# State-space layer with routed experts: step size kept in PSUM, skip and output additions on GpSimd, a fourth tile weighed there

## The chip, the cores and the metric

One core of a Trainium2 chip runs the whole program. The metric is the device time of the program in microseconds (us), lower is better. The engines are TensorE (PE in the profile; its weight loads are PEld), VectorE (DVE), ScalarE (ACT), GpSimd (POOL) and SyncE (SP), which issues the DMAs. Each has its own instruction queue and works it in order; they meet by semaphores.

## The reference

A layer norm with modulation, a selective state-space scan, a residual, a second layer norm, and a mixture of eight experts (two chosen per token) with a shared expert, and a second residual. x is (4, 1024, 128), float32.

```python
h = _layernorm(x) * (1 + ca) + sa
# attention part: causal conv of 4 taps and silu -> xc; 16 states
dt = softplus(xc @ x_proj_dt_w.T @ dt_proj_w.T + dt_proj_b)
h_t = exp(dt_t * A) * h_(t-1) + dt_t * B_t * xc_t
y_t = sum_n(h_t * C_t) + D_param * xc_t
x = x + ga * y
h = _layernorm(x) * (1 + cb) + sb
# experts: silu((h @ w1 + b1) * (h @ w3 + b3)) @ w2 + b2, top 2 of 8 by softmax scores
y = einsum("te,ted->td", rw, oe)
x = x + gb * (y + shared_expert(h))
```

## The kernel before

The 4096 tokens are cut into NCH = 8 chunks of CH = 512 tokens, two for each batch row. In most stages features lie on the partitions and 512 tokens along the free axis, so a tile is 128 x 512 float32, and one PSUM bank. Of the eight banks, `misc` serves the convolution, the projections, the step size and the output in turn; `x2_bank` collects the first residual; `y_bank` collects the experts' output; `r_bank` holds the routing weight of one tile.

The program is a static schedule. Each engine has a loop over t from 0 to END, 32 steps (HALF) to a stage c; h is the step within it. In stage c the scan of chunk c runs: at even h VectorE forms the input of one of 16 states (L1157) and scans it (L1168), and at odd h GpSimd multiplies the state with C (`product`, L556 and L561) and adds it to the sum of its group (L565). Beside it run the preparation of chunk c + 1 (normalise, transpose, convolve, step size, decays) and the head and experts of the chunks before. The tables at the top (PREP, SCAN, HEAD, Z_AT, S_AT, G_AT and their LATE and LAST forms for the last two chunks) name the step at which each piece is issued; within one step the order is that of the loop body. The constant FAST = 6: chunks 0 to 5 use the ordinary tables.

The pieces that matter here:

- Step size dt of the next chunk, a softplus. ScalarE: `softplus_ends` (L658, L662), `softplus_exp` (L666, L668, the latter 1 + e into `one_e` in SBUF), `softplus_log` (L673, with table loads for Ln and Exp around it). VectorE: `step_miss` (L1080), `step_size` (L1087, into `misc`), `step_sum` (L1095, into `dt_sb`), `scan_input` (L1101, dt times xc into `u_bank`). GpSimd: `step_base` (L569). Then ScalarE computes 16 decays (L681) from `dt_sb`.
- First residual. `residual_start` puts x into `x2_bank` by an identity matmul (L953) and adds D * ga * xc by four transposing products with `gate_diag[:, 1]` (L955); `residual_add` adds the five groups of states (L964) through `gate_diag[:, 0]`. The last group signals `x2_ready`; VectorE takes the moments (L1049, L1056), GpSimd the norm tail (L506 to L522), ScalarE normalises (L620).
- Experts. 13 tiles a chunk, the first two shared. Per tile q: six matmuls (`experts_in`), u3 on ScalarE (L689), the product on VectorE (`hidden`, L1177), the silu on ScalarE (L705), for routed tiles the weighing by `r_bank` on VectorE (`weigh`, L1186), and the output matmul into `y_bank` (L942). For q in POOLED = (5, 7, 9) of chunks below FAST ScalarE copies the weights to `r_sb` (`save_weights`, L712) and GpSimd weighs (L581), because GpSimd does not read PSUM here.
- Output. `last_eviction` (L749) scales `y_bank` into `v2`; TensorE's `output` adds x2 by an identity matmul and transposes v2 by four fp32 products into `misc` (L973, L975); ScalarE copies it out (L754) and SyncE stores it.

In the profile line L856 is `add_transposed` and L851 `tok_to_feat`, helpers of several callers; float32 matmuls show as two records each, transposes as one.

Of the kernel before, what the change touches and what calls it, by code (L numbers as in the profile page):

```python
# [59 lines left out]
Z_AT = (15, 17, 19, 21, 24, 26, 27, 30, 32, 35, 38, 42, 44)  # L60
S_AT = (19, 18, 21, 35, 33, 37, 36, 38, 45, 46, 46, 49, 47)
G_AT = (29, 27, 35, 37, 39, 41, 44, 45, 47, 49, 52, 53, 55)

Z_LATE = (15, 15, 17, 19, 23, 25, 27, 30, 31, 32, 35, 36, 39)
S_LATE = (14, 20, 18, 26, 22, 29, 30, 37, 31, 37, 35, 37, 40)
G_LATE = (25, 26, 31, 32, 33, 34, 35, 36, 37, 38, 39, 41, 41)
Z_LAST = (18, 18, 19, 21, 23, 24, 24, 27, 28, 29, 30, 31, 36)
S_LAST = (17, 17, 18, 21, 23, 24, 26, 28, 28, 33, 29, 35, 38)
# [17 lines left out]
LATE = dict(route_exp=24, route_1=25, route_2=25, route_3=26, route_5=27, route_t=29, route_out=29, weight=30,
            bias=30, out_1=43, out_sum=43, out_2=53)
LAST_HEAD = dict(route_exp=14, route_1=13, route_2=13, route_3=16, route_5=18, route_t=19, route_out=21, weight=21,
                 bias=20, out_1=39, out_sum=38, out_2=40)
# [1233 lines left out]
```

## Time and profile before

| | |
|---|---|
| median of three runs | 527.5 us (527.45 to 530.47) |
| the profiled execution | 530.1 us, its span 528.3 us |
| TensorE busy | 462.1 us, 87% of the span |
| VectorE busy | 432.6 us, 82% |
| ScalarE busy | 363.8 us, 69% |
| GpSimd busy | 359.0 us, 68% |
| granted TensorE clock, mean | 0.948 |
| DMA | 75.26 MB, 142 GB/s |

The busy times are sums over the whole span; the scans of the eight chunks start at about 30, 73, 123, 179, 236, 293, 349 and 405 us, the last ends near 457 us, and the experts of the last chunks follow alone. GpSimd is done by then, VectorE and ScalarE are half idle, and TensorE is busy to the end. So shares over the span mix stretches with different limits, and the rows are best read stage by stage. DMA moves the rows of B and C to all partitions and keeps ahead of the engines.

### The profile page before, as it was taken

How to read it: one execution, taken by the hardware profiler on the slowest of the kernel's cores; microseconds unless marked ns; L12 is line 12 of the kernel's file. 1: busy time of each engine (PE TensorE's matmuls, PEld its weight loads, DVE VectorE, ACT ScalarE, POOL GpSimd, SP SyncE). 2: the span in 40 equal slices, each digit the busy share in tenths (PEclk: the TensorE clock that was granted, in tenths of full speed). 3: DMA queues.
4: the chain of work that ended last, by engine and by line, in shares of the span. 5: the costliest groups of instructions: out<-in, count | busy, mean ns of one | idle time of the engine just before them, and what ended most of it. 6: DMA issues, size and time to landing. Idle time of an engine off the chain costs nothing.

```text
span 528.3 us, 6695 instructions
## 1 busy us (share of the span) xinstructions
PE 462.1 (87%) x1786; PEld 267.0 (51%) x1786; DVE 432.6 (82%) x819; ACT 363.8 (69%) x625; POOL 359.0 (68%) x406
## 2 busy tenths in 40 slices
PE   3609648778999899989999899979998899999997
PEld 3206534455445554665556554654565546644543
DVE  2387898998989989997899799979999998754442
ACT  4495585679668965897579957896679655346542
POOL 2528978975899669965998489966996897410000
PEclk9958986988999999997999899999999999999999
DMA  6192686554245524644455534563454442000000
GB/s 199 48 335 87 207 253 262 197 187 160 105 157 202 157 105 159 180 159 156 133 184 175 180 119 160 168 184 119 146 198 136 162 167 87 20 2 0 21 0 20
DMA packets 32329, 75.26 MB, mean 142 GB/s; under 512 B 3268, under 2 KB 15508, under 8 KB 32292
## 3 DMA queue, kind: packets, MB, share of 16 engines
q1 hardware_dynamic: 31916, 74.81, 43.6%
q8 instruction: 14, 0.23, 0.2%
q14 instruction: 23, 0.19, 0.1%
q10 hardware_dynamic: 376, 0.03, 0.1%
HBM read 72.16 MB, written 2.62 MB: 142 GB/s over the span
## 4 chain that ended last, share of the span: by engine, by line
PE 47%; ACT 13%; issue 5%; POOL 5%; DVE 4%; DVEq 0%; POOLq 0%; ACTq 0%
PE y_bank L942 14%; ACT decay L681 8%; PE x_bank L856 4%; PE r_bank L930 4%; PE p_bank L910 3%; PE p_bank L918 3%; PE p_bank L914 3%; PE p_bank L911 3%; PE p_bank L920 3%; PE p_bank L919 3%; PE misc L869 3%; POOL hc L561 2%; ACT work L689 1%; DVE work L1177 1%; POOL acc L565 1%
## 5 line engine op out<-in xcount | busy, mean ns | idle before, releaser
L942 PE MATMUL y_bank<-work,w_sb 128*128 128x512 f32 (+1 forms) x208 | 113.5, 634 | 0.0
L561 POOL TENSOR_TENSOR hc<-h_s,c_all 128x512 f32<-128x512 f32 x77 | 99.2, 1288 | 13.3 <-DVE h_s L1168 13.3
L565 POOL TENSOR_TENSOR acc<-acc,hc 128x512 f32<-128x512 f32 x77 | 100.1, 1300 | 6.0
L1177 DVE SCALAR_TENSOR_TENSOR work<-p_bank,vec,work 128x512 f32<-128x512 f32 (+1 forms) x104 | 76.7, 737 | 28.0 <-ACT work L689 26.7
L689 ACT ACTIVATE work<-p_bank,vec 128x512 f32<-128x512 f32 (+1 forms) x104 | 70.5, 678 | 36.6 <-PE p_bank L914 36.6
L1157 DVE TENSOR_TENSOR in_bank<-u_bank,b_all 128x512 f32<-128x512 f32 x128 | 88.4, 691 | 2.0
L705 ACT ACTIVATE work<-work 128x512 f32<-128x512 f32 (+1 forms) x104 | 62.8, 625 | 36.3 <-DVE work L1186 20.6
L681 ACT ACTIVATE decay<-dt_sb,a_neg 128x512 f32<-128x512 f32 x128 | 81.1, 710 | 7.1 <-DVE dt_sb L1095 7.0
L1168 DVE TENSOR_TENSOR_SCAN h_s<-decay,carry,in_bank 128x512 f32<-128x512 f32 x64 | 81.6, 1275 | 1.1
L1168 DVE TENSOR_TENSOR_SCAN h_s<-decay,in_bank 128x512 f32<-128x512 f32 x64 | 77.7, 1214 | 4.3 <-POOL acc L556 3.3
L556 POOL TENSOR_TENSOR acc<-h_s,c_all 128x512 f32<-128x512 f32 x51 | 65.2, 1279 | 12.6 <-DVE h_s L1168 10.5
L910 PE MATMUL p_bank<-h_hi,w_hi 128*128 128x512 f32 (+1 forms) x104 | 66.9, 643 | 3.1 <-ACT work L689 2.8
L1186 DVE TENSOR_TENSOR work<-r_bank,work 128x512 f32<-128x512 f32 x70 | 47.6, 681 | 22.8 <-PE r_bank L930 11.0
L856 PE MATMUL x_bank<-gate_diag,acc 128*128 128x128 f32 x408 | 58.1, 296 | 8.6 <-POOL acc L556 8.6
L856 PEld LDWEIGHTS x_bank<-gate_diag,acc 128*128 128x128 f32 x408 | 54.6, 208 | 19.1 <-POOL acc L556 11.2
L918 PE MATMUL p_bank<-h_hi,w_hi 128*128 128x512 f32 (+1 forms) x104 | 44.7, 430 | 8.5 <-DVE work L1177 8.1
L942 PEld LDWEIGHTS y_bank<-work,w_sb 128*128 128x128 f32 (+1 forms) x208 | 32.1, 188 | 25.1 <-issue 22.4
L920 PE MATMUL p_bank<-h_lo,w_hi 128*128 128x512 f32 (+1 forms) x104 | 42.5, 409 | 0.0
L919 PE MATMUL p_bank<-h_hi,w_lo 128*128 128x512 f32 (+1 forms) x104 | 42.2, 406 | 0.0
L914 PE MATMUL p_bank<-h_lo,w_hi 128*128 128x512 f32 (+1 forms) x104 | 42.1, 405 | 0.0
L911 PE MATMUL p_bank<-h_hi,w_lo 128*128 128x512 f32 (+1 forms) x104 | 41.7, 401 | 0.0
L910 PEld LDWEIGHTS p_bank<-h_hi,w_hi 128*128 128x128 f32 (+1 forms) x104 | 19.4, 187 | 34.9 <-issue 19.9
(155 smaller groups left out, 698.2 us busy)
## 6 DMA issues: line engine op xcount, KB each, us to landing
b_all<-bc_scratch SPq DMA_DIRECT2D x64, 512.0 KB, 4.7
c_all<-bc_scratch SPq DMA_DIRECT2D x64, 512.0 KB, 4.1
x_sb<-in_L_attn_x_dram SPq DMA_DIRECT2D x8, 256.0 KB, 4.5
out_dram<-v SPq DMA_DIRECT2D x8, 256.0 KB, 2.4
work<-in_L_ffn_w_dram SPq DMA_DIRECT2D x2, 704.0 KB, 5.2
w_sb<-in_L_ffn_w_dram SPq DMA_DIRECT2D x1, 704.0 KB, 8.3
bc_scratch<-bc_rows SPq DMA_DIRECT2D x8, 64.0 KB, 4.2
decay<-in_L_wmod_dram SPq DMA_DIRECT2D x1, 384.0 KB, 3.5
```

What stands on the lines that cost most here:

```text
L556: pool.tensor_tensor(a, h, c_all[:, slot(k, n), :], ALU.mult).then_inc(cmul, 1)
L561: pool.tensor_tensor(hc[:, t % 2, :], h, c_all[:, slot(k, n), :], ALU.mult).then_inc(cmul, 1)
L565: pool.tensor_tensor(a, a, hc[:, t % 2, :], ALU.add).then_inc(acc_step, 1)
L681: act.activation(decay[:, n, :], dt_sb[:, :], ACT.Exp, scale=a_neg[:, n:n + 1])\
L689: act.activation(u3[0:m, g % 2, :], p3_bank[0:m, :], ACT.Identity, bias=vec[0:m, B3 + j:B3 + j + 1])\
L705: act.activation(dst, z_sb[0:m, g % ZRING, :], ACT.Silu).then_inc(s_done, 1)
L856: mm = pe.matmul(to[:, s * P:(s + 1) * P], src[:, s * P:(s + 1) * P], diag, start=False, stop=last and s == SUB - 1)
L910: pe.matmul(p3_bank[0:m, :], w3_hi[:, cols], h2_hi[:, k % 2, :], start=True, stop=False)
L942: pe.matmul(y_bank[:, :], w2_sb[0:m, j, :], hg[0:m, slot_of(k, q), :], start=first, stop=last)\
L1157: dve.tensor_tensor(in_bank[:, :], u_bank[:, :], b_all[:, slot(k, n), :], ALU.mult).then_inc(ub_done, 1)
L1168: dve.tensor_tensor_scan(h_s[:, n % HRING, :], decay[:, n, :], in_bank[:, :], first, ALU.mult, ALU.add).then_inc(scan_done, 1)
L1177: dve.scalar_tensor_tensor(z_sb[0:m, g % ZRING, :], p1_bank[0:m, :], vec[0:m, B1 + j:B1 + j + 1], u3[0:m, g % 2, :], ALU.add, ALU.mult).th ...
```

## The change

Four edits, and new step tables throughout.

1. dt and 1 + e live in `misc` (PSUM). ScalarE writes 1 + e there, Ln reads it from there (and waits for `miss_ready`), VectorE's `step_miss`, `step_size`, `step_sum` and `scan_input` read and write `misc`, and ScalarE copies dt to `dt_sb` ahead of the first decay. The next transposes into `misc` wait for that copy and for `u_ready`.
2. The skip term D * xc: for chunks 1 to 7 ScalarE multiplies xc by D in place (`skip_term`) and GpSimd adds it to the sum of state group 3 right after that group's first product. TensorE's four products with `gate_diag[:, 1]` remain for chunk 0 alone.
3. The output: TensorE transposes `v2` into `y_bank` (four transposes) and no longer adds x2. ScalarE copies the bank to `v2` and GpSimd adds x2 (`output_add`); for chunks 6 and 7 VectorE does both in one addition. The next chunk's first matmul into `y_bank` waits for the copy.
4. POOLED becomes (3, 5, 7, 9), POOL_LAG 6.

```diff
-SCAN = dict(decay_end=1, gates=5, x2_start=19)
-SUMS = (24, 24, 31, 31, 35)
+SCAN = dict(decay_end=3, skip=5, gates=15, x2_start=21)
+SUMS = (25, 29, 30, 31, 33)
...
-MOMENTS = 4
-TAIL = 4
-SILU_TABLE = 2
+MOMENTS = 3
+TAIL = 5
+SILU_TABLE = 7
...
-POOLED = (5, 7, 9)
+POOLED = (3, 5, 7, 9)
 VRING = 1
-POOL_LAG = 5
+POOL_LAG = 6
...
+                    if k and i == SKIP_GROUP:
+                        pool.wait_ge(cmul, NS * k + n + 1)
+                        pool.wait_ge(skip_ready, k)
+                        pool.tensor_tensor(a, a, xc[:, k % 2, :], ALU.add).then_inc(acc_step, 1)
...
+            def output_add(k):
+                pool.wait_ge(out_moved, k + 1)
+                pool.wait_ge(x2_done, k + 1)
+                pool.tensor_tensor(v2[:, :], v2[:, :], x2[:, k % 2, :], ALU.add).then_inc(out_ready, 1)
...
-                act.activation(one_e[:, :], z_abs[:, :], ACT.Identity, bias=1.0).then_inc(eone_ready, 1)
+                act.activation(misc[:, :], z_abs[:, :], ACT.Identity, bias=1.0).then_inc(eone_ready, 1)
...
                 act.wait_ge(eone_ready, k + 1)
-                act.activation(l_one[:, :], one_e[:, :], ACT.Ln).then_inc(lone_ready, 1)
+                act.wait_ge(miss_ready, k + 1)
+                act.activation(l_one[:, :], misc[:, :], ACT.Ln).then_inc(lone_ready, 1)
...
                 if first == 0:
                     act.wait_ge(dt_ready, k + 1)
+                    act.activation(dt_sb[:, :], misc[:, :], ACT.Copy).then_inc(dt_saved, 1)
+                    act.wait_ge(dt_saved, k + 1)
...
+            def skip_term(k):
+                act.wait_ge(u_ready, k + 1)
+                act.activation(xc[:, k % 2, :], xc[:, k % 2, :], ACT.Identity, scale=vec[:, DPAR:DPAR + 1])\
+                   .then_inc(skip_ready, 1)
...
             def output(k):
                 act.wait_ge(out_ps, k + 1)
-                act.activation(v2[:, :], misc[:, :], ACT.Copy).then_inc(out_ready, 1)
+                act.activation(v2[:, :], y_bank[:, :], ACT.Copy).then_inc(out_moved, 1)
...
                 if first and k:
-                    pe.wait_ge(v2_ready, k)
+                    pe.wait_ge(*((out_moved, k) if k <= FAST else (out_ready, k)))
...
-                pe.wait_ge(xc_ready, k + 1)
...
-                add_transposed(x2_bank, xc[:, k % 2, :], gate_diag[:, 1, :], False)
+                if k == 0:
+                    pe.wait_ge(xc_ready, 1)
+                    add_transposed(x2_bank, xc[:, 0, :], gate_diag[:, 1, :], False)
...
-                pe.wait_ge(x2_done, k + 1)
-                pe.matmul(misc[:, :], ident[:, :], x2[:, k % 2, :], start=True, stop=False)
                 pe.wait_ge(v2_ready, k + 1)
-                add_transposed(misc, v2, ident[:, :], True).then_inc(out_ps, 1)
+                tok_to_feat(y_bank, v2[:, :].rearrange("p (s d) -> p s d", s=SUB)).then_inc(out_ps, 1)
...
-                dve.tensor_tensor(dt_sb[:, :], misc[:, :], z_pos[:, :], ALU.add).then_inc(dt_ready, 1)
+                dve.tensor_tensor(misc[:, :], misc[:, :], z_pos[:, :], ALU.add).then_inc(dt_ready, 1)
...
-                dve.tensor_tensor(u_bank[:, :], dt_sb[:, :], xc[:, k % 2, :], ALU.mult).then_inc(u_ready, 1)
+                dve.tensor_tensor(u_bank[:, :], misc[:, :], xc[:, k % 2, :], ALU.mult).then_inc(u_ready, 1)
```

Steps in the ordinary tables that the argument uses: the last x_bank group moves from step 35 to 33 of its stage's count (h = 3 to h = 1 of the next), `route_t` from 31 to 32, the bias matmuls (L1036) from 32 to 33, dt from 26 to 27, the moments from h = 4 to 3, `decay_end` from h = 1 to 3, `out_1` from 57 to 56, `out_sum` from 60 to 58, `out_2` from 62 to 58. S_AT of tiles 3 and 4 goes from 35 and 33 to 37 and 36.

## Rows read from the trace of the kernel before

**Rows 1.** Windows by stage: length, busy us (count) of each engine, clock, DMA.

```profile
222.75:280.02 57.27, 55.29 (x211) 32.14 (x211) 51.45 (x99) 44.30 (x79) 45.62 (x53) 0.94 0.49 158
...
336.22:391.75 55.53, 52.55 (x212) 30.30 (x211) 50.16 (x91) 44.35 (x79) 44.97 (x53) 1.00 0.50 157
...
445.75:528.30 82.55, 77.53 (x291) 41.26 (x289) 42.33 (x105) 38.92 (x67) 11.40 (x15) 1.00 0.04 10
```

**Rows 2.** Windows of parts A, B and the next A, same columns.

```profile
304.40:338.80 34.40, 34.17 (x126) 18.36 (x125) 33.62 (x47) 23.21 (x40) 32.84 (x32) 1.00 0.46 153
338.80:359.50 20.70, 17.72 (x85) 11.48 (x84) 17.45 (x45) 20.01 (x37) 11.71 (x11) 1.00 0.56 169
359.50:394.40 34.90, 34.90 (x128) 18.89 (x127) 32.86 (x48) 24.42 (x43) 33.32 (x42) 1.00 0.46 152
```

**Rows 3.** Timeline of ScalarE in part B: start, us, engine, instruction, idle before.

```profile
340.19 3.77 ACT L681 ACTIVATE decay<-dt_sb,a_neg 128x512 f32<-128x512 f32 x6
...
348.11 0.58 ACT L754 ACTIVATE v<-misc 128x512 f32<-128x512 f32 x1
...
350.86 1.32 ACT L681 ACTIVATE decay<-dt_sb,a_neg 128x512 f32<-128x512 f32 x2
...
353.75 1.28 ACT L705 ACT_TABLE_LOAD   x1
...
355.57 0.67 ACT L689 ACTIVATE work<-p_bank,vec 128x512 f32<-128x512 f32 x1
```

**Rows 4.** Timeline of GpSimd, end of A and B of the stage after.

```profile
388.40 1.60 POOL L565 TENSOR_TENSOR acc<-acc,hc 128x512 f32<-128x512 f32 x1
...
392.68 1.73 POOL L569 TENSOR_TENSOR z_pos<-z_pos,xn 128x512 f32<-128x512 f32 x1
...
407.48 1.29 POOL L556 TENSOR_TENSOR acc<-h_s,c_all 128x512 f32<-128x512 f32 x1 [3.21 <-DVE h_s L1168]
```

**Rows 5.** Timeline of TensorE in part B of an earlier stage.

```profile
283.99 1.12 PE L942 MATMUL y_bank<-work,w_sb 48*128 48x512 f32 x2
...
294.81 0.82 PE L1036 MATMUL y_bank<-rw_t,b_part 24*128 24x512 bf16 x3 [2.00 <-ACT rw_t L826]
...
298.94 1.16 PE L856 MATMUL x_bank<-gate_diag,acc 128*128 128x128 f32 x8
```

**Rows 6.** Groups by line and shape: count, busy us, mean ns, idle before.

```profile
L1186 DVE TENSOR_TENSOR work<-r_bank,work 128x512 f32<-128x512 f32 x70 | 47.6, 681 | 22.8 <-PE r_bank L930 11.0 <-issue 8.1 <-ACT work L705 3.7
...
L581 POOL TENSOR_TENSOR work<-r_sb,work 128x512 f32<-128x512 f32 x18 | 23.0, 1279 | 0.0
...
L856 PE MATMUL x_bank<-gate_diag,xc 128*128 128x128 f32 x64 | 9.3, 292 | 0.0
...
L754 ACT ACTIVATE v<-misc 128x512 f32<-128x512 f32 x8 | 4.6, 580 | 1.2 <-PE misc L856 1.2
...
L851 PE MATMUL x_bank<-ident,xn 128*128 128x128 f32 x32 | 4.8, 272 | 0.0
```

**Rows 7.** Chain of work that ended last, of its pieces two: start, us, what.

```profile
452.50 0.86 PE misc L973 x2
453.36 0.89 PE misc L856 x8
```

**Rows 8.** Per line, ns min/median/max; last, a wait of VectorE in the first scan.

```profile
L1080 DVE SCALAR_TENSOR_TENSOR xn<-one_e,z_abs x8: 691/922/2791, 25.5 to 388.0; 128x512 f32<-128x512 f32 x8
...
L1101 DVE TENSOR_TENSOR u_bank<-dt_sb,xc x8: 674/1040/1435, 29.0 to 403.4; 128x512 f32<-128x512 f32 x8
...
67.01 0.69 DVE L1095 TENSOR_TENSOR dt_sb<-misc,z_pos 128x512 f32<-128x512 f32 x1 [1.92 <-POOL z_pos L569]
```

**Rows 9.** Timeline of ScalarE: an eviction of y_bank.

```profile
280.10 1.28 ACT L626 ACT_TABLE_LOAD   x1
...
282.07 0.77 ACT L749 ACTIVATE v<-y_bank,mods 128x512 f32<-128x512 f32 x1
```

**Rows 10.** Timeline of TensorE: the last products.

```profile
523.89 1.16 PE L856 MATMUL misc<-ident,v 128*128 128x128 f32 x8
```

More of the change, by code:

```diff
@@ L50 @@
 SINGLE = [(n,) for n in range(NS)]
+SKIP_GROUP = 3
 ARING = 3
@@ L57 @@
 FAST = NCH - 2
[L60 to L68, printed above, removed]
@@ L69 @@
-G_LAST = (18, 19, 23, 25, 26, 27, 28, 29, 30, 33, 35, 37, 37)
+Z_AT = (15, 17, 19, 21, 25, 27, 28, 30, 32, 35, 38, 39, 41)
+S_AT = (16, 20, 20, 37, 36, 41, 40, 46, 42, 51, 43, 51, 50)
+G_AT = (27, 28, 35, 37, 39, 41, 43, 45, 47, 49, 52, 53, 55)
+Z_LATE = (15, 16, 17, 19, 22, 25, 27, 28, 33, 33, 36, 39, 41)
+S_LATE = (23, 21, 26, 31, 23, 34, 32, 36, 37, 37, 41, 40, 42)
+G_LATE = (29, 27, 30, 32, 34, 35, 36, 38, 39, 40, 41, 42, 43)
+Z_LAST = (15, 16, 16, 20, 21, 21, 25, 26, 28, 28, 31, 33, 36)
+S_LAST = (19, 16, 22, 22, 25, 22, 28, 25, 27, 30, 33, 33, 35)
@@ L72 @@
+G_LAST = (19, 18, 23, 24, 26, 27, 28, 29, 30, 34, 35, 37, 39)
 AHEAD = dict(x_stats=3)
-PREP = dict(xn1=1, xn1_t=3, h_t=3, conv_1=6, conv_2=6, conv_silu=8, bc=10, rows=11, sizes=12, ends=18, softplus=21,
-            miss=23, log=24, base=24, l_zero=25, dt=26, decay_1=27, decay_2=28, decay_3=30, decay_4=30, decay_5=31)
+PREP = dict(xn1=1, xn1_t=3, h_t=2, conv_1=6, conv_2=6, conv_silu=8, bc=10, rows=10, sizes=12, ends=16, softplus=20,
+            miss=24, log=24, base=23, l_zero=26, dt=27, decay_1=27, decay_2=30, decay_3=30, decay_4=31, decay_5=31)
@@ L86 @@
[L86 to L89, printed above, removed]
-MOMENTS = 4
-TAIL = 4
-SILU_TABLE = 2
+HEAD = dict(x2_stats=3, x2_out=6, xn2=7, xn2_t=10, h2=10, mask=11, low=10, high=12, logits=12, n_max=12,
+            route_exp=24, route_1=26, route_2=27, route_3=28, route_5=31, route_t=32, route_out=32, weight=34,
+            bias=33, out_1=56, out_sum=58, out_2=58, out_add=63)
@@ L95 @@
+LATE = dict(route_exp=24, route_1=25, route_2=25, route_3=27, route_5=27, route_t=27, route_out=27, weight=29,
+            bias=34, out_1=46, out_sum=49, out_2=49, out_add=46)
+LAST_HEAD = dict(route_exp=13, route_1=12, route_2=15, route_3=18, route_5=18, route_t=19, route_out=19, weight=22,
+                 bias=20, out_1=36, out_sum=48, out_2=39, out_add=45)
+MOMENTS = 3
+TAIL = 5
+SILU_TABLE = 7
 TIMES = {}
@@ L225, in adds_before @@
 def adds_before(k, i):
-    return sum(len(g) - 1 for a in range(k) for g in groups(a)) + sum(len(g) - 1 for g in groups(k)[:i])
+    return (sum(len(g) - 1 for a in range(k) for g in groups(a)) + sum(len(g) - 1 for g in groups(k)[:i])
+            + max(k - 1, 0) + (k > 0 and i > SKIP_GROUP))
 def adaln_kernel(nc, x, conv_w, conv_b, xdt_w, dt_w, dt_b, b_w, c_w, a_log, d_par, gate_w, gate_b,
@@ L604, in _ @@
                     step_base(k)
+                if (k := due("out_add", t)) is not None and k < FAST:
+                    output_add(k)
                 if t in (9, 17):
@@ L772, in _ @@
                     decays(k, 14, NS)
+                if (k := due("skip", t)) is not None and k:
+                    skip_term(k)
                 if h == SILU_TABLE:
@@ L826, in _ @@
                     act.activation(rw_t[:, k % 2, :], r_bank[0:3 * E, :], ACT.Copy).then_inc(rwt_ready, 1)
-                if (k := due("out_2", t)) is not None:
+                if (k := due("out_2", t)) is not None and k < FAST:
                     output(k)
@@ L1237, in router_7, with output @@
                    .then_inc(r3_ready, 1)
+            def output(k):
+                dve.wait_ge(out_ps, k + 1)
+                dve.wait_ge(x2_done, k + 1)
+                dve.tensor_tensor(v2[:, :], y_bank[:, :], x2[:, k % 2, :], ALU.add).then_inc(out_ready, 1)
             for t in range(END):
@@ L1288, in _ @@
                     scan_state(c, h // 2)
+                if (k := due("out_2", t)) is not None and k >= FAST:
+                    output(k)
                 if t == 11:
```

39 lines of the change are left out of this document (15 added, 24 removed).

## The prediction

> **What bounds the kernel now.** I read first the stages in the table of windows [rows 1]. A stage is one scan of a chunk; from the third on they are alike, 55.5 to 57.3 us long. In each TensorE is busy for nearly all of it (52.55 us of 55.53, 55.29 of 57.27) and VectorE for about 50 to 51.5. GpSimd and ScalarE are near 45. So two engines are nearly full and neither total says which wait decides. The last window, after the scans, is TensorE's alone: 77.53 of 82.55 us.
>
> Then I cut a stage where the chain changes hands, at the end of `step_base` (L569) and at the end of the moments of the residual (L1056), and asked for the windows of the parts [rows 2]. The reader is to see two different kernels. In part A, moments to base, 34.4 us, TensorE has 34.17, VectorE 33.62 and GpSimd 32.84, the rest of it gaps between its instructions: all three are full and ScalarE has 10 us to spare. In part B, base to the next moments, 20.7 us, ScalarE has 20.01 and the other three have 3 to 9 us free. The next A has the same 34.9. What a change is worth is read from these two: in B from ScalarE's queue, in A from whichever of the three stays fullest.
>
> ScalarE's timeline of B [rows 3] shows its content: decays from 340.19 as soon as dt is there, two more of them (1.32) at 350.86, four normalisations, then a table load with one silu (353.75 to 355.57), and only then the u3 of the next tile, for which VectorE has waited and behind which the moments stand in its queue. GpSimd's timeline [rows 4] shows the reverse: it works without a break to L569 and idles 3.21 us in B. Two of its additions in A last 1.60 and 1.73 us where the others last 1.27 to 1.29; each lies beside a VectorE instruction with two SBUF inputs (L1080, L1087). TensorE's timeline of B [rows 5] has one real wait, 2.00 us at L1036 for the routing weights, with the last x_bank group behind it at 298.94.
>
> **The change, part by part.** Prices are from [rows 6].
>
> TensorE. The skip term through `gate_diag[:, 1]` goes for chunks 1 to 7: eight records of 0.292 us that overlap; eight of this kind add 0.89 us to a full TensorE in the chain of waits [rows 7]. The output loses the matmul of x2 with the identity (0.86 in the chain) and its four fp32 products (eight records, 0.89) become four transposes as at L851: one record each instead of two, 32 for eight chunks [rows 6], so by half of 0.89 some 0.5. Together 0.89 + 0.86 + 0.39 = 2.14 us less per chunk.
>
> VectorE. One `weigh` less per chunk below FAST: 0.68. L1080, L1087 and L1101 now have one input in PSUM. With two SBUF inputs they take 0.69 to 2.79 (L1080) and 0.67 to 1.44 (L1101) [rows 8]; their lowest value is the price of the new form, so medians of 0.92 and 1.04 fall by 0.23 and 0.37, L1087 by about as much as L1080. In all some 1.5 us per chunk. The Trainium skill (SBUF — State Buffer, Practical consequences) says that a VectorE instruction with two SBUF inputs contends with a GpSimd instruction that reads SBUF, and one with at most one SBUF input does not. By that rule the three would cost their lowest value always and never hold GpSimd up; the spread of L1080 agrees.
>
> GpSimd. One more weighed tile in A (q = 3, after the norm tail): +1.28. The skip addition at state 12 and the output addition after state 15: +1.29 each, both in B, where 11.71 of 20.70 are busy and 3.21 are one idle gap [rows 2, 4]. The two stretched additions should fall to 1.28: -0.32 and -0.45. A thus grows by 1.28 - 0.77 = 0.5, at worst by 1.28. If the cover in B were gone, the two additions would cost 2.6.
>
> ScalarE. A copy of dt out of PSUM ahead of the decays (as L754, 0.58), a skip product (0.63 like a silu or an exp from SBUF) and one more `save_weights` (0.6). Both of the latter are in A, where it has 10 us free. In B the list before the decisive u3 changes so: +0.58 for the copy; the output copy L754, now at step 26 ahead of the decays, -0.5; the last two decays, moved from h = 1 to h = 3, -1.23 [rows 3]; the table load and silu, since no silu stands between h = 1 and h = 4 any more, -1.82. Net about -3.0. B by ScalarE: 20.7 to 17.7. TensorE there: 17.7 - 1.25 = 16.5; VectorE 17.45 less 0.4, with state 13 now scanned ahead of dt (1.2 moved into A): 15.9. So B is about 17.9 if nothing else takes over.
>
> TensorE's 2.00 us wait: the last x_bank group is now at step 33 and stands with one tile's `experts_in` between `route_t` (32) and the bias (33). GpSimd's product 15, which it needs, comes six instructions of 1.29 and the skip addition of 1.29, 9 us, after the base, in time. That wait can vanish; it is partly the same time as B's 3 us, so it isn't counted twice.
>
> The y_bank is now held until the transposed output has been copied out. Today its eviction L749 starts at 282.07 [rows 9] and the next chunk's first tile goes in at 283.99 [rows 5]. New: eviction to 282.8, four transposes to 283.4 or after a tile's six matmuls, copy to about 284.2, and between the transposes and the first tile out stand six matmuls (1.4 us). I cost this at nothing; without that cover it is about 0.6 + 0.1 us per chunk on TensorE. Behind that wait stand all of TensorE's later matmuls.
>
> Sum per stage of 55.1 us (34.4 + 20.7): A 34.9 plus B 17.9 is 52.8, or -2.3. In stages where TensorE's records are longer (55.29 busy [rows 1]) its own sum, 57.27 - 2.14 = 55.1, decides: -2.1. I take -2.1 for each of the five stages alike: -10.5. Bounds of one stage: -0.9 (A +1.28 and TensorE's 2.14 only) and -4.1 (2.14 and the whole wait of 2.00).
>
> The first scan: VectorE waits 1.92 us for the base behind GpSimd at 67.01 [rows 8]; dt is now due after the scan of state 13, which fills it: -1.2 (0 to -1.9). Second scan: stretched L1080, L1087, L1101 become short, less the copy of dt, at a stretch where GpSimd is the full engine: -1.0 (0 to -2). Last scan: no dt, hence no ScalarE list; -1.2 of TensorE's 2.14 (0 to -2.1). After the scans: chunk 6's output 1.25 less on a full TensorE, and at the very end the four products (1.16 us [rows 10]) become 0.6 while VectorE's addition of 0.69 replaces a copy of 0.58: -0.4; together -1.6 (0 to -3, since the last tables are also laid anew).
>
> Total: -10.5 - 1.2 - 1.0 - 1.2 - 1.6 = -15.5. The profiled execution took 530.1 us (span 528.3), so 514.6 for it; the median of the runs is 527.5, so **512.0**.
>
> **Rivals.**
> (a) More: the wait at L1036 goes besides TensorE's 2.14 us, -4.1 for each of the five stages, -20.5 - 5.0: 502. For it: that wait is in every stage. Against: GpSimd's A can't get shorter than 34.4 and B not below TensorE's 16.5, 50.9 in all.
> (b) No change: GpSimd decides. A grows by the full 1.28, and B does not shrink since the silus put off leave hg slots and s_sb late, so VectorE waits in the weighings instead. +1.28 x 5 - 5.0 (the other stretches as above) = +1.4: 529. For it: A is full on GpSimd today. It decides if B gains under 1.3 us. The Trainium skill (GPSIMD Engine Reference, Engine selection) tells authors to put two-input elementwise work on VectorE, GpSimd being about 2 times slower. By that rule the moves lose; the rows agree on the price, 1.28 against 0.68, and the case turns on who is idle.
> (c) Slower: the y_bank hand-over. If ScalarE comes to the eviction late, behind the Ln and Exp table loads of the softplus (2.56 us ahead of it in its queue), then eviction 0.77, transposes 0.5 and copy 0.58 follow one by one and TensorE stands, 4.4 us a chunk. It decides when the stall is above the 2.14 us saved. With 4.4 in seven chunks against 2.14 saved, and the dt copy uncompensated in five: 7 x 2.3 + 5 x 0.6 - 2.2 (the first two scans) = +17: 544. Against: today's eviction already comes behind those loads and there are 1.4 us of matmuls on either side.
>
> **How the numbers follow.** Forecast 0.63, (a) 0.17, (b) 0.12, (c) 0.08. About 1% (5 us) is what a measurement of this kernel can tell from no change. The forecast (507 to 519 by itself) and (a) are faster, 0.80; (b) is the same, 0.12; (c) slower, 0.08. Range: from (a)'s 502, the sum of the upper bounds of a gain, to 524, where each stage gives only its lower bound (-0.9 x 5 = -4.5, beside nearly nothing elsewhere); it leaves out (b) and (c), 2 in 10.
>
> **What would show it.** After: L973 gone, L856 with xc only for chunk 0, 32 more transposes; TensorE's idle at L1036 near 0; L1080, L1087, L1101 at 0.69 to 0.74 and L569 at 1.28. Part A about 35 us, part B about 18. ScalarE's u3 that ends the wait some 12 us after the first decay, not 15.4. It is wrong if GpSimd's idle gap in B persists at 3 us with longer stages, or if TensorE shows idle before the first L942 of a chunk, released by ScalarE's copy (c), or if A grows past 36 us (b).

## The result, and the profile after

| | before | after |
|---|---|---|
| median of four runs each, us | 528.99 (527.45 to 532.75) | 500.93 (499.23 to 502.58) |
| profiled execution, us (span) | 530.1 (528.3) | 501.98 (500.2) |
| mean granted clock of the span | 0.948 | 0.962 |

The ratio is 0.9459, interval 0.9392 to 0.9527: 28 us faster. The sum of the prediction was 15.5 us and its range ended at 502, so the sign was right and the size was not: the median lies 1 us outside the range.

Parts 1 and 2 of the profile's page after (busy time of each engine, and the granted clock in 40 slices):

```profile
PE 438.8 (88%) x1682; PEld 249.2 (50%) x1682; DVE 424.6 (85%) x815; ACT 372.9 (75%) x641; POOL 376.6 (75%) x425
...
PEclk9957987979999999999999999999999999999999
```

The clock row has no digit under 9 behind its tenth slice any more. Where the time went is read, in the profiled execution of each kernel, from the starts of `scan_input`, one for each chunk: 29.04, 72.79, 121.56, ..., 403.40 us before and 29.90, 70.09, 118.37, ..., 381.50 after.

| stretch | before | after | difference | forecast |
|---|---|---|---|---|
| ahead of the first scan | 29.04 | 29.90 | +0.9 | 0 |
| first scan | 43.75 | 40.19 | -3.6 | -1.2 |
| second scan | 48.77 | 48.28 | -0.5 | -1.0 |
| five stages | 281.84 | 263.13 | -18.7 | -10.5 |
| last scan and the rest | 124.9 | 118.7 | -6.2 | -2.8 |

The table of windows of before over the five stages (length, busy us and count of TensorE, its weight loads, VectorE, ScalarE and GpSimd, then clock and DMA):

```profile
121.56:403.40 281.84, 269.50 (x1051) 155.67 (x1050) 258.45 (x483) 219.42 (x384) 226.37 (x249) 0.97 0.48 156
```

The windows of after: first all five stages, then two single ones that answer to [rows 1], then the parts A and B of one stage and B of another, which answer to [rows 2].

```profile
118.37:381.50 263.13, 254.04 (x980) 141.54 (x978) 251.23 (x479) 227.05 (x397) 238.79 (x261) 1.00 0.51 167
...
118.37:170.87 52.50, 50.62 (x196) 28.09 (x194) 49.84 (x98) 45.17 (x81) 46.80 (x57) 1.00 0.48 158
224.21:277.06 52.85, 50.72 (x195) 27.91 (x194) 49.84 (x98) 45.54 (x81) 48.37 (x59) 1.00 0.52 171
...
180.16:214.88 34.72, 33.38 (x113) 16.82 (x111) 33.75 (x46) 27.82 (x50) 33.23 (x33) 1.00 0.52 178
214.88:233.16 18.28, 17.48 (x86) 11.51 (x87) 17.70 (x53) 17.69 (x31) 14.22 (x14) 1.00 0.64 182
...
268.83:286.12 17.29, 16.77 (x81) 10.68 (x80) 16.36 (x52) 16.77 (x29) 14.39 (x17) 1.00 0.56 172
```

Each of the five stages now has the full clock. In the two shown TensorE and VectorE are within 1 us of each other in their busy totals (50.72 and 49.84 of 52.85), and in B three engines are each busy to within 1 us of its length. Part A has stayed where it was.

Per line (ns min/median/max) two of the VectorE steps and the GpSimd addition, whose counterparts before stand in [rows 8] and [rows 4]:

```profile
L1100 DVE SCALAR_TENSOR_TENSOR xn<-misc,z_abs x8: 680/682/692, 25.7 to 367.7; 128x512 f32<-128x512 f32 x8
L1118 DVE TENSOR_TENSOR u_bank<-misc,xc x8: 673/689/700, 29.9 to 381.5; 128x512 f32<-128x512 f32 x8
L575 POOL TENSOR_TENSOR z_pos<-z_pos,xn x8: 1260/1271/1280, 26.4 to 372.3; 128x512 f32<-128x512 f32 x8
```

The spread is gone on both engines: at most 0.70 us where [rows 8] had 2.79 and 1.44, and 1.28 where [rows 4] had 1.73.

ScalarE's timeline in a part B of after, the place of [rows 3]:

```profile
269.86 0.59 ACT L692 ACTIVATE dt_sb<-misc 128x512 f32<-128x512 f32 x1
270.48 1.95 ACT L697 ACTIVATE decay<-dt_sb,a_neg 128x512 f32<-128x512 f32 x3
...
280.22 0.57 ACT L852 ACTIVATE rw_t<-r_bank 24x512 bf16<-24x512 f32 x1
280.70 1.63 ACT L633 ACTIVATE xn<-x_sb,shift,rstd 128x128 f32<-128x128 f32 x4
282.23 0.66 ACT L705 ACTIVATE work<-p_bank,vec 128x512 f32<-128x512 f32 x1
...
283.76 1.32 ACT L697 ACTIVATE decay<-dt_sb,a_neg 128x512 f32<-128x512 f32 x2
285.10 1.28 ACT L721 ACT_TABLE_LOAD   x1
```

The last two decays and the table load stand behind the u3 (282.23) that VectorE waits for. It comes 11.75 us after the first decay (270.48); in [rows 3] it came 15.4 after.

TensorE's timeline beside it, the place of [rows 5]:

```profile
267.69 0.66 PE L877 MATMUL y_bank<-ident,v 128*128 128x128 f32 x4 [0.52 <-ACT v L771]
...
278.15 0.39 PE L1047 MATMUL r_bank<-ident_b,rw_part 128*24 128x128 bf16 x4
278.48 1.16 PE L882 MATMUL x_bank<-gate_diag,acc 128*128 128x128 f32 x8
280.96 0.82 PE L1056 MATMUL y_bank<-rw_t,b_part 24*128 24x512 bf16 x3
```

The bias matmuls (L1056) have no idle ahead of them where [rows 5] has 2.00 us. The one new wait is that of the output transposes for the eviction, 0.52 here.

### The profile page after: what moved, and what is told of

It reads as the page before. It is cut to its first block, busy times and chain, and to the rows that moved or that the text cites. A ratio compares the mean times of both kernels' runs of the same rounds, so it can differ in the third digit from the quotient of the medians.

```text
span 500.2 us, 6531 instructions
## 1 busy us (share of the span) xinstructions
PE 438.8 (88%) x1682; PEld 249.2 (50%) x1682; DVE 424.6 (85%) x815; ACT 372.9 (75%) x641; POOL 376.6 (75%) x425
## 4 chain that ended last, share of the span: by engine, by line
PE 35%; DVE 22%; ACT 19%; issue 14%; POOL 7%; DMA 1%; ACTq 0%; DVEq 0%; POOLq 0%
PE y_bank L968 9%; DVE h_s L1185 8%; ACT decay L697 8%; DVE in_bank L1174 6%; PE misc L895 6%; PE r_bank L956 3%; PE p_bank L936 3%; ACT xn L633 2%; PE p_bank L944 2%; DVE work L1194 2%; PE p_bank L940 2%; ACT work L705 2%; PE p_bank L937 2%; PE p_bank L945 2%; PE p_bank L946 2%
## 5 line engine op out<-in xcount | busy, mean ns | idle before, releaser
L571 POOL TENSOR_TENSOR acc<-acc,hc 128x512 f32<-128x512 f32 x77 | 98.6, 1281 | 6.0
L1194 DVE SCALAR_TENSOR_TENSOR work<-p_bank,vec,work 128x512 f32<-128x512 f32 (+1 forms) x104 | 76.7, 737 | 20.9 <-ACT work L705 18.3
L936 PE MATMUL p_bank<-h_hi,w_hi 128*128 128x512 f32 (+1 forms) x104 | 65.0, 625 | 2.9 <-ACT work L705 2.8
L882 PEld LDWEIGHTS x_bank<-gate_diag,acc 128*128 128x128 f32 x408 | 53.7, 203 | 17.3 <-POOL acc L558 6.4
L1203 DVE TENSOR_TENSOR work<-r_bank,work 128x512 f32<-128x512 f32 x64 | 43.6, 680 | 15.8 <-issue 7.5
L944 PE MATMUL p_bank<-h_hi,w_hi 128*128 128x512 f32 (+1 forms) x104 | 44.7, 430 | 9.8 <-DVE work L1194 9.6
L968 PEld LDWEIGHTS y_bank<-work,w_sb 128*128 128x128 f32 (+1 forms) x208 | 33.3, 188 | 24.2 <-issue 20.3
L940 PE MATMUL p_bank<-h_lo,w_hi 128*128 128x512 f32 (+1 forms) x104 | 41.7, 401 | 0.9 <-POOL h_lo L579 0.9
L946 PE MATMUL p_bank<-h_lo,w_hi 128*128 128x512 f32 (+1 forms) x104 | 41.5, 399 | 0.0
L945 PE MATMUL p_bank<-h_hi,w_lo 128*128 128x512 f32 (+1 forms) x104 | 41.3, 397 | 0.0
L937 PE MATMUL p_bank<-h_hi,w_lo 128*128 128x512 f32 (+1 forms) x104 | 41.2, 396 | 0.0
L956 PE MATMUL r_bank<-rw_t,sel_expert 24*128 24x512 bf16 x88 | 33.8, 384 | 1.7 <-ACT r_sb L728 1.1
```

Source lines behind the costliest of these rows:

```text
L571: pool.tensor_tensor(a, a, hc[:, t % 2, :], ALU.add).then_inc(acc_step, 1)
L882: mm = pe.matmul(to[:, s * P:(s + 1) * P], src[:, s * P:(s + 1) * P], diag, start=False, stop=last and s == SUB - 1)
L936: pe.matmul(p3_bank[0:m, :], w3_hi[:, cols], h2_hi[:, k % 2, :], start=True, stop=False)
L968: pe.matmul(y_bank[:, :], w2_sb[0:m, j, :], hg[0:m, slot_of(k, q), :], start=first, stop=last)\
L1194: dve.scalar_tensor_tensor(z_sb[0:m, g % ZRING, :], p1_bank[0:m, :], vec[0:m, B1 + j:B1 + j + 1], u3[0:m, g % 2, :], ALU.add, ALU.mult).th ...
```

## The experiments

All ratios are against runs of the kernel before on the same chip; its medians there are 528.53 to 530.51 us, so small differences between experiments are given by the ratios too. Five stages means the window from the third `scan_input` to the eighth, 281.84 us before and 263.13 after.

### 1. The order of the steps, taken out of the changed kernel

The first theory was that the step tables (the wait at the bias gone, ScalarE's list in B shorter) bring most of the gain. Three kernels put one of them back each.

**e1**, the last x_bank group and the bias at their places of before:

```diff
-SUMS = (25, 29, 30, 31, 33)
+SUMS = (25, 29, 30, 31, 35)
...
-            bias=33, out_1=56, out_sum=58, out_2=58, out_add=63)
+            bias=32, out_1=56, out_sum=58, out_2=58, out_add=63)
```

> The kernel after, but the last x_bank group is again at step 35 and the bias matmuls stand right behind route_t at step 32, so that TensorE has nothing between the transposes of the routing weights and the matmuls that need them. Theory K (clock and wait): TensorE idles again 1.5 to 2 us in each of five stages, its granted clock falls below 1.00 in the stretch behind (0.84 to 0.92 as before), and the time grows by 5 x 2.5 to 3 = 12 to 15 us, to about 514. Theory L (the list of ScalarE alone set part B): the wait lies beside ScalarE's list and the time stays within 3 us of 501.

Measured 529.38 us, ratio 0.9988 (0.9960 to 1.0016): all of the gain is gone, far more than any theory gave. The run mixes two things, though. The waits of its five stages (engine, line and what it waited for, us in total, times, longest):

```profile
DVE stats L1069 <- PE x_bank L882: 22.5, 5, 5.6
...
PE y_bank L1056 <- ACT rw_t L852: 12.7, 5, 2.7
```

The moments were moved to h = 3 by the change and now meet a sum that comes two steps later, 4.5 us a stage. So e1 says that the group must move with the moments, and says nothing clean of the wait at L1056.

**e5**, the bias alone one step earlier, nothing else:

```diff
-            bias=33, out_1=56, out_sum=58, out_2=58, out_add=63)
+            bias=32, out_1=56, out_sum=58, out_2=58, out_add=63)
```

> The kernel after with one number back: the bias matmuls at step 32, right behind route_t, while the last x_bank group stays at step 33 (in the first run of this kind it went back too, and VectorE then stood for the moments). TensorE idles for the routing weights about 2 to 2.7 us a stage. Theory K (the idle and the clock that falls behind it): 5 x 3 = +15 us, to about 516, with granted clock under 1.00 in the stages. Rival: the idle is only moved within TensorE's slack of 1.5 to 2 us a stage, and the time stays within 5 us of 501.

Measured 523.46 us, ratio 0.9875 (0.9818 to 0.9933). One number of a table costs 22.5 of the 28 us, 18.4 of them in the five stages. Windows over its five stages, its waits, and TensorE's timeline behind one of them:

```profile
117.18:398.72 281.54, 264.28 (x980) 149.71 (x978) 252.21 (x478) 227.53 (x397) 238.40 (x261) 0.95 0.48 156
...
PE y_bank L1056 <- ACT rw_t L852: 12.6, 5, 2.7
...
233.88 1.45 PE L1056 MATMUL y_bank<-rw_t,b_part 24*128 24x512 bf16 x3 [2.71 <-ACT rw_t L852]
235.27 2.08 PE L882 MATMUL x_bank<-gate_diag,acc 128*128 128x128 f32 x8
...
237.57 0.63 PE L937 MATMUL p_bank<-h_hi,w_lo 128*128 128x512 f32 x1
...
240.90 0.39 PE L937 MATMUL p_bank<-h_hi,w_lo 128*128 128x512 f32 x1
```

The same 980 records as in the changed kernel are busy for 264.28 us instead of 254.04, at a clock of 0.95 instead of 1.00. The reader is to see the price of the idle in two parts: 12.6 us in which TensorE stands, and 10.2 us by which its records behind it are longer. The first group after the idle takes 2.08 us where it takes 1.16 in a full stream, and L937 takes 0.63 and three microseconds later 0.39. The granted clock of this profile is 0.50 from 235.20 to 238.20 us and 1.00 from 240.00 to 241.50. These are the two levels, 1.2 and 2.4 GHz: the engine was idle for 2.7 us and ran at the lower one behind it. VectorE then stands too: it waits 9.0 us in the five stages for the x_bank group behind the bias (3.7 in e9 below).

**e6**, ScalarE's list as before:

```diff
-S_AT = (16, 20, 20, 37, 36, 41, 40, 46, 42, 51, 43, 51, 50)
+S_AT = (16, 20, 20, 35, 33, 41, 40, 46, 42, 51, 43, 51, 50)
...
-SCAN = dict(decay_end=3, skip=5, gates=15, x2_start=21)
+SCAN = dict(decay_end=1, skip=5, gates=15, x2_start=21)
...
-SILU_TABLE = 7
+SILU_TABLE = 2
```

> The kernel after with ScalarE's list in part B as before: the last two decays at h = 1, the silus of tiles 3 and 4 at 35 and 33, the silu table at h = 2. Theory L: u3 comes 3 us later, the moments too, TensorE idles behind it as in the kernel before with its wait gone, and its clock falls: 5 x 4 = +20, to about 521. Rival (work only): the list is covered, under +5 us.

Measured 527.76 us, ratio 0.9938 (0.9912 to 0.9965). This too takes nearly everything back, more than the +20 that was expected. Its windows and waits:

```profile
120.29:405.15 284.86, 264.54 (x982) 148.08 (x980) 248.69 (x479) 226.89 (x396) 238.53 (x261) 0.95 0.47 154
...
DVE work L1194 <- ACT work L705: 30.9, 11, 4.0
...
PE p_bank L936 <- ACT work L705: 9.2, 5, 1.9
```

VectorE's wait for u3 grows from 6.3 us to 30.9, and TensorE, which no longer stands at L1056, stands at L936 for the tile's slot instead (and 8.2 us more ahead of the transposes). Again single idles of up to 1.9 us, again 10 us of longer records. The wait that the one part of the change takes away comes back under another name if the other part is missing.

### 2. The same order, put into the kernel before

**e2**, the wait at the bias taken out:

```diff
-SUMS = (24, 24, 31, 31, 35)
+SUMS = (24, 24, 31, 31, 33)
...
-            route_1=24, route_2=25, route_3=28, route_5=31, route_t=31, route_out=32, weight=34, bias=32, out_1=57,
+            route_1=24, route_2=25, route_3=28, route_5=31, route_t=32, route_out=32, weight=34, bias=33, out_1=57,
```

> The kernel before, with the last x_bank group at step 33, route_t at 32 and the bias matmuls at 33, nothing else. Theory K: the wait of 2.0 us at the bias matmuls goes, TensorE's clock stays at 1.00 in all stages, 5 x 2.5 = -12 us, to about 516. Theory L: ScalarE's list of 20 us in part B stays and so does the stage; 0 to -3 us, 525 to 528.

Measured 537.93 us, ratio 1.0142 (1.0090 to 1.0195): 1.4% slower, where both theories had a gain or nothing. Waits and windows of its five stages:

```profile
PE p_bank L910 <- ACT work L689: 9.2, 5, 1.9
PE misc L851 <- ACT xn L620: 5.0, 5, 1.2
...
119.95:407.37 287.42, 272.19 (x1052) 156.76 (x1051) 257.83 (x484) 220.59 (x383) 225.37 (x249) 0.95 0.47 153
```

The 9.4 us at L1036 have become 14.2 us further down, and the clock of the stages is 0.95, as in e6. TensorE reaches the next thing it needs from ScalarE earlier and stands there.

**e3**, ScalarE's list shortened, the wait left:

```diff
-S_AT = (19, 18, 21, 35, 33, 37, 36, 38, 45, 46, 46, 49, 47)
+S_AT = (19, 18, 21, 37, 36, 37, 36, 38, 45, 46, 46, 49, 47)
...
-SCAN = dict(decay_end=1, gates=5, x2_start=19)
+SCAN = dict(decay_end=3, gates=5, x2_start=19)
...
-SILU_TABLE = 2
+SILU_TABLE = 7
```

> The kernel before, with ScalarE's list in part B shortened as the change does it: the last two decays from h = 1 to h = 3, the silus of tiles 3 and 4 from steps 35 and 33 to 37 and 36, the load of the silu table from h = 2 to h = 7. Theory L: u3 comes 3 us earlier, the moments too, -2 to -3 us a stage, 5 x 2.5 = -12, to about 516. Theory K: the wait for the routing weights is ahead of all that is moved, so it and the clock stay; 0 to -4 us, 524 to 528.

Measured 524.28 us, ratio 0.9876 (0.9828 to 0.9923). VectorE's wait for u3 falls from 16.1 us in five stages to 3.9, but the 8.9 us at L1036 stay, and the stages shorten by 5.9 us.

**e4**, both edits together:

> The kernel before with both edits of order and none of the work moved. If the order alone gives what the sum missed, -15 to -18 us (about 511), and the work taken off TensorE the rest. If the work taken off is what counts (2.14 us a chunk), the order gives under 6 us and this stays above 522.

Measured 515.13 us, ratio 0.9707 (0.9666 to 0.9749). Windows of e3 and of e4:

```profile
119.28:395.26 275.98, 265.01 (x1052) 154.68 (x1051) 257.46 (x483) 219.58 (x383) 225.69 (x249) 0.98 0.48 159
```

```profile
117.93:386.85 268.92, 264.65 (x1058) 152.40 (x1057) 257.95 (x484) 217.94 (x383) 226.28 (x249) 1.00 0.49 163
```

Alone the two edits give +7.5 and -6.1 us, together -15.3. The order of the steps, with no work removed, is over half of the whole gain. With both in, TensorE is busy 264.65 of 268.92 us: it has next to no idle left. From e3 to e4 its busy time hardly changes (265.01 and 264.65), so the 7.1 us between these two are nearly all standing and not clock.

### 3. How much of it is the clock

**e9** is e5 with three matmuls of zero weights added ahead of the bias in the five stages and the stage ahead of them, so that TensorE is busy in the idle and adds zeros to the bank:

```diff
+                    if k < FAST:
+                        pe.wait_ge(zero_set, 1)
+                        for _ in range(3):
+                            pe.matmul(y_bank[:, :], zero_w[:, :], conv_diag[:, :, :].rearrange("p a b -> p (a b)"),
+                                      start=False, stop=False)
```

> The kernel with the bias matmuls early (523.5 us), and three float32 matmuls of 128x512 with zero weights put between the transposes of the routing weights and the bias matmuls, so that TensorE works (2.6 us, as three of 0.86) where it idled for 2.7. They add zero to y_bank. Theory K1 (most of the cost of the idle is the lower granted clock behind it): the clock stays near 1.00 and the time falls to 505 to 510, although TensorE has five times 2.6 us more to do. Theory K2 (the wait itself and what is queued behind it is the cost): the time stays at 520 to 525.

Measured 511.40 us, ratio 0.9659 (0.9601 to 0.9716): 12 us faster than e5 with 2.84 us more of TensorE work in each stage. Its windows, and TensorE's timeline at one filling:

```profile
114.95:386.18 271.23, 265.79 (x1009) 147.28 (x1007) 252.87 (x479) 227.75 (x397) 238.54 (x261) 1.00 0.51 162
...
225.11 2.84 PE L1060 MATMUL y_bank<-conv_diag,zero_w 128*128 128x512 f32 x6
227.90 0.82 PE L1064 MATMUL y_bank<-rw_t,b_part 24*128 24x512 bf16 x3
228.65 1.16 PE L885 MATMUL x_bank<-gate_diag,acc 128*128 128x128 f32 x8
```

The group behind the same stretch takes 1.16 us again where e5 had 2.08, and the clock is 1.00. Without the 14.2 us of zeros TensorE's records sum to 251.6 us against 264.28 in e5. Taking the zeros to last as long as the idle that they fill (2.84 and 2.7 us), this cuts e5's loss in the stages: from 281.54 to 271.23 is what the clock cost (10.3 us), from 271.23 to 263.13 what the standing itself cost (8.1).

**e13** does the same to the kernel before, with two smaller fillers ahead of L1036 (64 x 64 weights, all zero):

```diff
+                    if k < FAST:
+                        for _ in range(2):
+                            pe.matmul(y_bank[0:64, :], ident[0:64, 64:128],
+                                      conv_diag[0:64, :, :].rearrange("p a b -> p (a b)"),
+                                      start=False, stop=False)
```

> The kernel before, and in its place of idle (between the transposes of the routing weights and the bias matmuls) two float32 matmuls with zero weights for chunks 0 to 5, 64 x 64 of zeros against 512 columns, some 1.7 us of work where TensorE idled 1.5 to 2.0. They add zero. No work is moved, no step changed. Theory K1 (the clock that falls behind the idle is a term of its own): the granted clock in the stages rises to 1.00 and the time falls by 0.8 to 1.5 us in the four of five stages that showed a clock under 1.00, -3 to -7, to 522 to 525. Theory K2 (clock without effect, the list of ScalarE decides part B): 0 to +2.

Measured 528.83 us, ratio 0.9992 (0.9964 to 1.0020): nothing. Windows and waits:

```profile
119.54:401.55 282.01, 273.04 (x1072) 153.19 (x1071) 258.64 (x484) 219.59 (x384) 226.57 (x249) 1.00 0.46 156
...
DVE work L1182 <- ACT work L689: 16.3, 11, 2.7
PE p_bank L910 <- ACT work L689: 5.2, 5, 1.0
```

The clock is 1.00 and the stages are as long as before, 282.01 us. ScalarE's list sets part B there (the wait for u3 is still 16.3 us), and a faster TensorE only reaches its wait for ScalarE sooner. The clock is worth 10 us where the list is short (e5, e9) and nothing where it is long.

### 4. The parts that move or remove work

**e7**, the changed kernel with 1 + e back in an SBUF tile `one_e` of its own (the four places that write or read it changed from `misc`):

```diff
-                dve.scalar_tensor_tensor(miss[:, :], misc[:, :], 1.0, z_abs[:, :], ALU.subtract, ALU.subtract)\
+                dve.scalar_tensor_tensor(miss[:, :], one_e[:, :], 1.0, z_abs[:, :], ALU.subtract, ALU.subtract)\
```

> The kernel after with 1 + e in SBUF again (dt stays in PSUM). L1080 and L1087's counterparts have two SBUF inputs again, take 0.9 to 0.96 instead of 0.69 us, and hold a GpSimd addition and the base up for 0.32 and 0.45. Theory C (contention, GpSimd sets part A): part A grows by 0.8 us, 5 x 0.8 plus 1 to 2 us in the first scans, +5 to +6: 506. Rival: part A has that much slack in GpSimd, under +2 us.

Measured 506.24 us, ratio 0.9545 (0.9497 to 0.9593), against an expected 506: the operand in PSUM is worth 5 us to the changed kernel (4.5 by the ratios, whose intervals overlap; of the runs themselves none does, 504.77 to 506.71 against 499.23 to 502.58). **e12** puts the same into e4 in the other direction:

> The kernel before with both edits of order (515.1 us by itself) and 1 + e in PSUM, none of TensorE's work moved. Theory C and the run with 1 + e back in SBUF (+5.3): -4 to -5, 510 to 511; what is left to 501 would be TensorE's 2.14 us a chunk. Rival: without the work taken off TensorE (52.3 of 52.6 us in a stage) the shorter VectorE instructions are worth nothing, 515.

Measured 511.27 us, ratio 0.9661 (0.9605 to 0.9717). By the medians it gains 3.9 us over e4, by the ratios 2.4, and the intervals overlap; its five stages are 267.04 us long against 268.92.

**e8**, the changed kernel with the four skip products on TensorE again in every chunk (the term is then added twice, so the run only prices the work):

```diff
-                if k == 0:
-                    pe.wait_ge(xc_ready, 1)
-                    add_transposed(x2_bank, xc[:, 0, :], gate_diag[:, 1, :], False)
+                pe.wait_ge(xc_ready, k + 1)
+                if k:
+                    pe.wait_ge(skip_ready, k)
+                add_transposed(x2_bank, xc[:, k % 2, :], gate_diag[:, 1, :], False)
```

> The kernel after with four products per chunk given back to TensorE for chunks 1 to 7 at the old place (residual_start), beside the addition on GpSimd, so the result is not that of the layer: it only prices the work, 0.89 us a chunk on TensorE. Theory W (TensorE's sum sets the stage): +0.89 x 6 to 7 = +5 to +6, 507. Theory G (GpSimd sets part A, where this lies): 0 to +2 us.

Measured 506.01 us, ratio 0.9539 (0.9488 to 0.9590): 5.1 us more than the changed kernel for seven chunks (4.2 by the ratios, again with overlapping intervals and runs that do not overlap, 503.9 to 506.73), where 7 x 0.89 is 6.2. Most of this work of TensorE is on the path of the changed kernel.

**e10** and **e11** ask which tiles GpSimd should weigh:

```diff
-POOLED = (3, 5, 7, 9)
+POOLED = (5, 7, 9)
```

> The kernel after with three tiles weighed by GpSimd (5, 7, 9) as before, and tile 3 by VectorE: GpSimd has 1.28 us less in part A, VectorE 0.68 more, ScalarE one copy of 0.59 less. Theory G (GpSimd sets part A): -1 x 5, 496. Theory D (VectorE, 33.6 to 33.8 of 34.7 us, is as full): +0.5 x 5 to 0, 501 to 504.

```diff
-POOLED = (3, 5, 7, 9)
+POOLED = (2, 5, 7, 9)
```

> The kernel after with tiles 2, 5, 7, 9 weighed by GpSimd instead of 3, 5, 7, 9. Tile 2's weighing is due at h = 4, ahead of the norm tail, where GpSimd now idles 0.84 to 1.26 us for the moments; part A has one instruction of 1.28 less on GpSimd. If GpSimd sets part A: -0.5 to -1 us a stage, 496 to 499. Rival: the normalisation behind the norm tail comes 0.3 to 1.3 us late and TensorE has no slack for it: +0 to +5.

e10 takes 500.88 us, ratio 0.9459 (0.9409 to 0.9510), the same as the changed kernel: the fourth tile is worth nothing. e11 takes 513.54 us, ratio 0.9713 (0.9660 to 0.9767), slower than every expectation. Waits of e10, then of e11, in the five stages:

```profile
DVE work L1203 <- ACT work L721: 6.4, 5, 2.3
```

```profile
DVE work L1203 <- ACT work L721: 11.7, 5, 3.4
PE p_bank L944 <- DVE work L1194: 9.7, 7, 1.9
```

Tile 3's silu is one of those that the change puts off. In the changed kernel, where GpSimd weighs tile 3, neither engine shows a wait of its weighing for a silu in the five stages. If VectorE weighs it, its in-order queue stands behind it, for 1.3 us a stage in e10 and 2.3 in e11. In e11 it has no tile 2 of its own to weigh ahead of tile 3 and so comes to it earlier; that this explains the larger wait is argued, not shown. The five stages of e10 are as long as those of the changed kernel all the same (263.25 us).

Tables of the last chunks as before in the changed kernel were not tried.

## Why the prediction was right or wrong

**The shape of a stage: right.** A was to stay about as long and B to shrink. Over four stages each, the mean A is 35.1 us (34.9 forecast, 34.7 before) and the mean B 17.3 (17.9 forecast, 20.9 before). The decisive u3 comes 11.75 us after the first decay (some 12 forecast), and in e6 the list alone brings the loss back.

**The prices of VectorE and GpSimd: right.** L1100 and L1118 are at 0.67 to 0.70 always, L575 at 1.26 to 1.28. The rule of the Trainium skill (SBUF — State Buffer, Practical consequences) that a VectorE instruction with at most one SBUF input does not contend with GpSimd agrees with the trace here; e7 puts 5 us on the part of it that 1 + e makes.

**TensorE's 2.14 us per chunk: a little large.** Its busy time in the five stages falls from 263.04 us in e12 to 254.04 at nearly the same clock, 1.8 a stage; the skip products are 4.0 of these 9 us (e8 against after). Windows of e12, then of e8:

```profile
115.72:382.76 267.04, 263.04 (x1051) 150.43 (x1050) 255.51 (x484) 217.48 (x383) 222.62 (x249) 1.00 0.49 164
```

```profile
115.11:382.38 267.27, 258.06 (x1021) 148.16 (x1021) 252.00 (x478) 227.17 (x397) 239.51 (x263) 0.99 0.50 164
```

**The hand-over of y_bank at nothing: right, and rival (c) did not come.** TensorE waits 1.6 us for the eviction in all five stages together, at most 0.5 at once, and never for the copy.

**Rival (b): did not come.** GpSimd has room for the moved work. The rule of the Trainium skill (GPSIMD Engine Reference, Engine selection) spoke against the moves. The rows agree with its price, 1.28 against 0.68 us, but on a stretch where VectorE is as full the fourth tile came out even (e10).

**The step that failed** is the choice of -2.1 for each stage: "In stages where TensorE's records are longer (55.29 busy [rows 1]) its own sum, 57.27 - 2.14 = 55.1, decides". It took 55.29 us as work. It was 52.6 us of work (52.55 for 212 records in the other stage of [rows 1], clock 1.00) and the rest the lower clock (0.94). The five stages gave -3.74 each (-18.7 against -10.5). The length that was forecast for a stage, 34.9 + 17.9 = 52.8, came out almost as it was (263.13 / 5 = 52.6); it was set against a stage of 55.1, while the mean of the five before was 56.4 (281.84 / 5). The timeline of TensorE before, in the stretch of [rows 5], shows what the forecast read over; the idle that ends at 294.81 lies between the first two of these records:

```profile
290.08 0.39 PE L919 MATMUL p_bank<-h_hi,w_lo 128*128 128x512 f32 x1
...
296.14 0.63 PE L911 MATMUL p_bank<-h_hi,w_lo 128*128 128x512 f32 x1
...
351.01 0.82 PE L1036 MATMUL y_bank<-rw_t,b_part 24*128 24x512 bf16 x3 [1.94 <-ACT rw_t L826]
...
352.09 0.39 PE L911 MATMUL p_bank<-h_hi,w_lo 128*128 128x512 f32 x1
```

Behind nearly the same idle one chunk later, at 351.01, the records stayed short. And the part B that was cut for the prediction, 338.80 to 359.50, was the only one of five that were read in which the clock had not fallen (0.84 to 0.92 in the others). Windows of part B before, another stage and then that one:

```profile
225.30:247.21 21.91, 19.98 (x84) 13.13 (x84) 18.69 (x53) 19.38 (x36) 11.75 (x12) 0.84 0.51 170
...
338.75:359.59 20.84, 17.86 (x86) 11.53 (x85) 17.59 (x45) 20.15 (x37) 11.77 (x11) 1.00 0.56 169
```

TensorE needs 19.98 us for what takes it 17.86 at the full clock. The wait of 2.00 us was put down as partly the same time as B's gain and so as worth nothing of its own. It was a limit of its own once the list was short: e4 against e3 shows this with no work removed (7.1 us in the five stages, nearly all standing). In the changed kernel the clock behind such a wait is a limit too: e5 and e9 have the two halves (8.1 standing, 10.3 clock).

**Rival (a)** had nearly the right size, -4.1 a stage against -3.74, and 502 in all against 500.93. Part of that is luck: of the 18.7 us, 9.0 are TensorE's work (e12 against after), 6.5 are shorter records for the same work (269.50 us before, 263.04 in e12), a term that it did not have, and about 3 are idle, where it counted 2.00 for each stage; and its 5.0 for the other stretches stand against 9.4 measured. It was turned down with the floor of 50.9 us of GpSimd's A and TensorE's B. Such a floor was no reason against it: the stages came to 52.5 and 52.85, above it.

**First scan, -3.6 where -1.2 was summed, bounds 0 to -1.9: mis-sized.** By the starts of `scan_input` it is 42.50 us in e3 and 42.51 in e4, 41.56 in e12 and 40.19 after: 1.2 by ScalarE's list, 1.0 by 1 + e in PSUM, 1.4 by the rest of the change. The gain of the shorter VectorE steps was put into the second scan and the later ones only, though the 2.79 us of L1080 in [rows 8] lies at 58.53 us, in the first. The bound of -1.9 counted one wait alone.

**Second scan, -0.5 where -1.0 was summed:** within its bounds, but the profiles can't tell it. With the same tables this stretch is 48.77 us long before and 47.21 in e13, and 48.28 after, 46.08 in e10 and 46.07 in e8. It differs by 2 us between kernels that are nearly alike, more than the term.

**Last scan and the rest, -6.2 where -2.8 was summed: mis-sized.** Neither the order nor 1 + e in PSUM brings any of it: e12 has 126.54 us here, before 124.9. TensorE in both kernels, from the last `scan_input` to the end:

```profile
403.40:528.30 124.90, 115.86 (x428) 61.84 (x426) 81.27 (x161) 65.02 (x111) 46.25 (x49) 0.98 0.19 59
...
406.56 0.82 PE L1036 MATMUL y_bank<-rw_t,b_part 24*128 24x512 bf16 x3 [1.99 <-ACT rw_t L826]
```

```profile
381.50:500.20 118.70, 108.97 (x402) 57.73 (x402) 81.14 (x162) 65.64 (x112) 52.01 (x55) 1.00 0.20 63
```

26 records less are three outputs and one skip term: by the prediction's own prices 3 x 1.25 + 0.89 = 4.6 us, of which it let only part count, though TensorE is the bound there. And the wait at L1036 occurs a sixth time, 1.99 us at 406.56, and is gone after. The sum had no term for that. What it is worth depends again on the rest: e5 puts it back into the changed kernel and this stretch grows by 4.0 us (122.68), while e4 takes it out of the kernel before and has 126.55 here. How much the new tables of the last chunks add was not tried.

**The range.** It was said to end at the sum of the upper bounds of a gain. The upper bounds given are 5 x 4.1, 1.9, 2, 2.1 and 3, together 29.5 us, which is 498 and not 502; 502 is rival (a) with the middle values elsewhere. The measured 500.93 lies within the bounds of the single terms taken together. The term of the five stages is mis-sized all the same, by 8.2 of the 12.6 us that the sum lacks.

**Put together:** the order gives about 15 us (e4), 1 + e in PSUM 2 to 5 (e12, e7), and what lies between e12 and the changed kernel is 10 us: about 5 of it are the skip products (e8), nothing is the fourth tile (e10), and the rest holds dt in PSUM, the output and the new tables of the last chunks, which were not told apart. These are not independent: ScalarE's list, TensorE's idle with the clock behind it, and TensorE's work lay close together as limits of a stage. With the list still long, taking the idle away loses 7.5 us (e2) and the full clock brings nothing (e13); the list alone brings 6 (e3).

## What to carry to other kernels

A wait of a nearly full TensorE can cost half as much again as its length (12.6 us of it cost 18.4 in e5), where the records behind it run at the lower clock; cost it by the same line's duration ahead of and behind the idle, and never take a sum of such long records as the engine's work. When a stage repeats, look at the clock of every repeat before one is chosen to be cut, and set the forecast length against the mean of all. Where several limits lie close together, work out what each edit gives with the others already in, not from the kernel as it stands: here two edits gave +7.5 and -6.1 us singly and -15.3 together.
